# Starting every SBUF buffer of a whole number of 2,048 bytes at a multiple of 2,048

## The chip, the cores and the metric

The kernel runs on one core of a Trainium2 chip. The metric is the device time of one execution in microseconds (us). The core's engines run side by side and wait for each other by semaphores: TensorE (PE in the profile, with its weight loads shown apart as PEld), VectorE (DVE), ScalarE (ACT), GpSimd (POOL) and SyncE (SP), which here issues all DMAs. SBUF is the on-chip memory of 128 partitions; a buffer begins at the same byte offset in each of them, and this offset is what the change is about.

## The reference, cut to what matters

```python
# a first block on x and ctx_2048, both (64, 64, 256): four 1x1 convolutions over 64 channels, one softmax
A  = softmax(einsum('bct,bcs->bts', conv(Wn, inorm(x)), conv(Wm, inorm(ctx))))
x  = conv(Wo, einsum('bcs,bts->bct', conv(Wl, ctx), A)) + x
# then two layers of cross attention, 16 heads of 128, with one bias key and value per head
for i in (1, 2):
    h = layer_norm(x, ln_scale, ln_offset)                     # D = 256
    q, k, v = h @ wq + bq, ctx @ wk + bk, ctx @ wv + bv         # 256 -> 16 * 128
    w = softmax(q @ concat(k, bias_k).T / sqrt(128))            # 64 queries, 65 keys
    x = x + (w @ concat(v, bias_v)) @ wo + bo
# and a feed-forward block
x = x + gelu(layer_norm(x) @ w_fc1 + b_fc1) @ w_fc2 + b_fc2      # 256 -> 1024 -> 256
```

All is float32. There are 64 * 64 = 4,096 tokens.

## The kernel before

**Precision.** A float32 product with a 128-column stationary operand is made of three passes in the type fp32r: each operand is split into a part `hi` (rounded to fp32r) and a part `lo` (the rest), and `three` (L1055) issues hi*hi, hi*lo and lo*hi into the same PSUM bank. So weights stand in SBUF as `w_hi_q`, `w_lo_q` and so on, activations as `h_hi`, `h_lo` (the normalised x), `c_hi`, `c_lo` (the context) and `cx_hi`, `cx_lo` (the attention's result).

**Work.** The tokens are cut into 8 blocks of 512. A first stage (32 pairs of batch entries, names with `z_`) runs for about 220 us, in plain float32. Then come 2 layers * 8 blocks * 8 units = 128 units, counted by U: 4 heads of two pairs of batch entries in each. In a unit TensorE does, in this order, `logits` (L1147, 32 small matmuls), `values` of the unit before (L1162, 64 small ones), six projections (`project`, each six matmuls of 512 columns from L1059: V for the group, or Q and K for the next one), and `output` (L1178, 24 matmuls of 256 columns). At the end the feed-forward block takes the 8 blocks once more: `m_fc1` (again L1059, with `w_q`) and `m_fc2` (L1221, 96 matmuls of 256 columns for a block). TensorE's order is written out by hand; two PSUM banks `ps_pr` take turns under the projections by a plan made ahead (`bank_plan`). ScalarE evicts the projections and makes the `hi` parts, VectorE does the softmax and most `lo` parts, GpSimd the `lo` parts of weights and context. The probabilities are turned by 32x32 squares on VectorE and moved by eight DMAs from `s_sb` to `pt_sb` (L314) in each unit.

**Which operand is which.** In `e.matmul(out, a, b)` the operand `a` is the stationary one, which a weight load (LDWEIGHTS) brings into the array, and `b` is the moving one, which streams through. For Q and K (L1081, L1085) the weights are stationary and h or c moves; for V (L1090) c is stationary and the weights move; in `output` cx is stationary and `w_o` moves; in `m_fc2` the gelu's `g_hi`, `g_lo` are stationary and `w_q` moves. A stationary operand is 128 floats (512 bytes) of a partition, a moving one 2,048 or 1,024 bytes.

**Where the buffers lie.** `Space.put` (L122) hands out SBUF from the bottom, rounding each size up to 64 bytes; `build` asks for the buffers in a fixed order. A buffer given an address (`at`) overlays another one. The first free byte of the program, rounded to 64, is 16,512 = 8 * 2,048 + 128. The eight weight buffers of 16,384 bytes and `q_sb` (12,288) keep that remainder of 128; `k_sb` has 8,320 bytes, so `v_sb` begins at a remainder of 256; `s_sb` takes 2,080 bytes (2,112 as rounded), so all that follow, `cx_hi`, `cx_lo`, `h_hi`, `h_lo`, `c_hi`, `c_lo`, `x_st`, `kv_st` (4,096 each) and `pt_sb` (2,048), begin at a remainder of 320:

| buffer | begins at | remainder by 2,048 | remainder by 512 |
|---|---|---|---|
| w_hi_q (the others 16,384 further on each) | 16,512 | 128 | 128 |
| q_sb, k_sb | 147,584, 159,872 | 128 | 128 |
| v_sb, s_sb | 168,192, 176,384 | 256 | 256 |
| cx_hi | 178,496 | 320 | 320 |
| h_hi, c_hi | 186,688, 194,880 | 320 | 320 |
| pt_sb | 211,264 | 320 | 320 |
| g_hi, g_lo (over w_hi_k, w_lo_k) | 49,280, 65,664 | 128 | 128 |
| last_hi, last_lo (over w_lo_v) | 98,432, 102,528 | 128 | 128 |

The last two rows overlay weights that are no longer needed: `g_hi`, `g_lo` hold the gelu's result in the feed-forward block, and `last_hi`, `last_lo` take the place of `cx_hi`, `cx_lo` in the very last unit (L216). The 24 matmuls of that unit's `output` are otherwise the same as in every other unit of the group, with the same weights.

Of the kernel before, what the change touches and what calls it, by code (L numbers as in the profile page):

```python
# [115 lines left out]
class Space:  # L116
# [5 lines left out]
    def put(self, name, shape, dtype=F32, at=None):  # L122
        size = 4
        for n in shape[1:]:
            size *= n
        if at is None:
            at = self.at
            self.at += (size + 63) // 64 * 64
        t = self.nc.alloc_sbuf_tensor_at(name, shape, dtype, offset=at)
        t_at = at  # L130
        return t, t_at
# [1149 lines left out]
```

## Time and profile before

| | us |
|---|---|
| median of 3 runs | 2163.37 (2163.34 to 2167.91) |
| the profiled execution, its own time | 2167.36 |
| span of its profile | 2165.6 |
| TensorE busy | 2130.0 (98%) |
| VectorE, ScalarE, GpSimd busy | 1042.7, 1055.5, 263.1 |

The profiled execution lies 4.0 us above the median of the runs, within their spread; its span begins with the first instruction and ends with the last, and 1.8 us of its time lie outside. Matmul records are long (a record covers the pipeline, 0.39 us for 512 columns), and they overlap; how fast matmuls follow each other is read from their starts.

### The profile page before, as it was taken

The numbers are of one execution on the slowest core, as the hardware profiler recorded it, in microseconds if no ns is written. First come the engines' busy times: TensorE is split into PE (matmuls) and PEld (weight loads), VectorE is DVE, ScalarE is ACT, GpSimd is POOL, SyncE is SP. The second block draws the span as 40 slices with busy tenths as digits, with TensorE's granted clock in tenths as the row PEclk, the third lists the DMA queues.
The fourth block names the chain that finished last, engine by engine and source line by source line (L and its number), as shares of the span: only waits on it lengthen the run. The fifth ranks groups of instructions, "written<-read, shape, count | busy, mean of one in ns | idle before, by whom it ended". The sixth has DMA issues, their size and how long they took to land.

```text
span 2165.6 us, 51982 instructions
## 1 busy us (share of the span) xinstructions
PE 2130.0 (98%) x22347; PEld 1814.5 (84%) x22347; DVE 1042.7 (48%) x2124; ACT 1055.5 (49%) x1859; POOL 263.1 (12%) x278
## 2 busy tenths in 40 slices
PE   8999999999999999999999999999999999999999
PEld 6766788888888888888888888888888888888888
DVE  7997444344444444444454343434343434455563
ACT  6766554444444444444544444444444444445654
POOL 4452220000000000001231000000000000011110
PEclk9999999999999999999999999999999999999999
DMA  5422122222222222223422222212121212233432
GB/s 171 138 65 80 20 49 49 50 50 50 49 50 50 50 50 50 50 50 110 122 72 49 50 50 50 50 42 58 42 58 41 56 43 51 58 71 95 133 98 69
DMA packets 447695, 140.16 MB, mean 65 GB/s; under 512 B 383052, under 2 KB 432618, under 8 KB 447466
## 3 DMA queue, kind: packets, MB, share of 16 engines
q1 hardware_dynamic: 447466, 136.83, 25.9%
q8 instruction: 177, 2.90, 0.5%
q14 instruction: 52, 0.43, 0.1%
HBM read 73.83 MB, written 29.36 MB: 48 GB/s over the span
## 4 chain that ended last, share of the span: by engine, by line
PE 93%; DVE 4%; SPq 1%; ACT 1%; issue 1%; DMA 0%; POOL 0%; POOLq 0%; DVEq 0%; ACTq 0%
PE ps_pr L1059 53%; PE ps_o L1178 16%; PE ps_c L1162 6%; PE ps_l L1147 6%; PE ps_o L1221 4%; PE ps_l L1031 2%; PE ps_o L1051 1%; PE ps_c L1041 1%; DVE z_p L754 1%; SPq L314 1%; PE ps_pr L1109 1%; DVE z_nmx L746 1%; DVE g_lo L854 1%; PE ps_pr L1020 1%; PE ps_pr L1023 0%
## 5 line engine op out<-in xcount | busy, mean ns | idle before, releaser
L915 DVE TENSOR_REDUCE small<-ps_l 128x8 f32<-128x520 f32 x128 | 89.4, 699 | 649.0 <-PE ps_l L1147 649.0
L680 ACT ACTIVATE cx_hi<-ps_c 128x512 fp32r<-128x512 f32 x254 | 150.9, 594 | 475.8 <-PE ps_c L1162 475.8
L1178 PE MATMUL ps_o<-w_hi_o,cx_hi 128*128 128x256 f32 x1016 | 285.9, 281 | 0.0
L1178 PE MATMUL ps_o<-w_hi_o,cx_lo 128*128 128x256 f32 x1016 | 283.7, 279 | 0.0
L1178 PE MATMUL ps_o<-w_lo_o,cx_hi 128*128 128x256 f32 x1016 | 283.7, 279 | 0.0
L616 ACT ACTIVATE k_sb<-ps_pr,prm 128x512 f32<-128x512 f32 x256 | 176.5, 689 | 182.9 <-PE ps_pr L1059 182.9
L1059 PE MATMUL ps_pr<-h_hi,w_hi_q 128*128 128x512 f32 x640 | 259.7, 406 | 2.2 <-ACT g_raw L635 2.2
L1059 PE MATMUL ps_pr<-h_hi,w_lo_q 128*128 128x512 f32 x640 | 252.8, 395 | 0.0
L1059 PE MATMUL ps_pr<-h_lo,w_hi_q 128*128 128x512 f32 x640 | 252.5, 395 | 0.0
L612 ACT ACTIVATE q_sb<-ps_pr,prm 128x512 f32<-128x512 f32 x256 | 176.7, 690 | 144.4 <-PE ps_pr L1059 144.4
L620 ACT ACTIVATE v_sb<-ps_pr 128x512 f32<-128x512 f32 x256 | 153.1, 598 | 144.6 <-PE ps_pr L1059 144.6
L1059 PE MATMUL ps_pr<-w_hi_v,c_hi 128*128 128x512 f32 x512 | 207.3, 405 | 0.0
L1059 PE MATMUL ps_pr<-c_hi,w_hi_k 128*128 128x512 f32 x512 | 202.6, 396 | 0.0
L1059 PE MATMUL ps_pr<-c_lo,w_hi_k 128*128 128x512 f32 x512 | 202.5, 396 | 0.0
L1059 PE MATMUL ps_pr<-c_hi,w_lo_k 128*128 128x512 f32 x512 | 202.5, 395 | 0.0
L1059 PE MATMUL ps_pr<-w_lo_v,c_hi 128*128 128x512 f32 x512 | 201.4, 393 | 0.0
L1059 PE MATMUL ps_pr<-w_hi_v,c_lo 128*128 128x512 f32 x512 | 200.1, 391 | 0.0
L1178 PEld LDWEIGHTS ps_o<-w_hi_o,cx_hi 128*128 128x128 f32 x1016 | 190.6, 188 | 7.2 <-issue 2.1
L1178 PEld LDWEIGHTS ps_o<-w_lo_o,cx_hi 128*128 128x128 f32 x1016 | 190.7, 188 | 4.8
L1178 PEld LDWEIGHTS ps_o<-w_hi_o,cx_lo 128*128 128x128 f32 x1016 | 190.6, 188 | 0.0
L909 DVE TENSOR_TENSOR cx_lo<-ps_c,cx_hi 128x512 fp32r<-128x512 f32 x254 | 158.8, 664 | 0.0
L1162 PE MATMUL ps_c<-pt_sb,v_sb 64*64 64x64 f32 x8192 | 148.6, 221 | 1.4 <-DMA pt_sb<-s_sb 1.4
(155 smaller groups left out, 3698.9 us busy)
## 6 DMA issues: line engine op xcount, KB each, us to landing
pt_sb<-s_sb SPq DMA_DIRECT2D x1024, 32.0 KB, 2.0
x_st<-x_scratch SPq DMA_DIRECT2D x41, 512.0 KB, 3.9
x_turned<-x_st SPq DMA_DIRECT2D x68, 128.0 KB, 3.3
x_t<-x_turned SPq DMA_DIRECT2D x17, 512.0 KB, 3.8
ct_st<-ctx_t SPq DMA_DIRECT2D x16, 512.0 KB, 4.1
x_scratch<-x_st SPq DMA_DIRECT2D x16, 512.0 KB, 3.2
w_raw_q<-weights SPq DMA_DIRECT2D x12, 512.0 KB, 5.1
z_x<-x SPq DMA_DIRECT2D x32, 128.0 KB, 2.3
```

Of the source, the lines that this page charges most:

```text
L612: e.activation(q_sb[:, place(idx), :], ps_pr[bank][:], ACT.Identity, bias=parameter(0, layer)[:, head:head + 1]).then_inc(S.q_ev, 1)
L616: e.activation(k_sb[:, idx % HG, :, 0:Q], ps_pr[bank][:].rearrange("p (a c) -> p a c", c=Q), ACT.Identity, bias=parameter(1, layer)[:, hea ...
L620: e.activation(v_sb[:, idx % PAIRS, :], ps_pr[bank][:], ACT.Copy).then_inc(S.v_ev, 1)
L680: e.activation(by_batch(context(U)[0], b), ps_c[b][:].rearrange("p (s q) -> p s q", q=Q), ACT.Copy).then_inc(S.cxhi_done, 1)
L909: e.tensor_tensor(lo, ps_c[b][:].rearrange("p (s q) -> p s q", q=Q), hi.bitcast(F32), ALU.subtract).then_inc(S.cxlo_done, 1)
L915: e.reduce_max(four(mx), logits, AX.X).then_inc(S.max_done, 1)
L1031: ins = e.matmul(ps_l[:, b, 256 * tc:256 * tc + 256], z_mn[:, b, P * tc:P * tc + P], z_mm[:], start=True, stop=True)
L1059: ins = e.matmul(dst, a, b, start=(n == 0), stop=(n == len(terms) - 1))
L1147: ins = e.matmul(ps_l[64 * b:64 * b + 64, i, KEYS * j:KEYS * j + KEYS], q_sb[:, place(HG * n + j), t:t + Q], k_sb[:, j, 2 * (p0 + i) + b, ...
L1162: ins = e.matmul(ps_c[b][64 * c:64 * c + 64, o:o + Q], v_sb[r, p0 + i, k:k + 64], pt_sb[r, HG * i + hh, :], start=True, stop=True, skip_gr ...
L1178: ins = e.matmul(ps_o[ph][:, D * i:D * i + D], a[:, i, P * hh:P * hh + P], b[:, hg, D * hh:D * hh + D], start=(hg == 0 and i == 0 and hh = ...
L1221: ins = e.matmul(ps_o[p // 2][:, D * (p % 2):D * (p % 2) + D], g[:, j, t], w, start=(j == 0 and n == 0), stop=(j == FT - 1 and n == 2))
```

## The change

`Space.put` rounds the address up, where a size is a whole number of 2,048 bytes, to the next multiple of 2,048, and to a multiple of 64 otherwise. Before, it rounded sizes to 64.

```diff
         if at is None:
-            at = self.at
-            self.at += (size + 63) // 64 * 64
+            step = 2048 if size % 2048 == 0 else 64
+            at = (self.at + step - 1) // step * step
+            self.at = at + size
         t = self.nc.alloc_sbuf_tensor_at(name, shape, dtype, offset=at)
```

Worked out by this rule, the weights begin at 18,432, `q_sb` at 149,504, `k_sb` at 161,792 (directly behind `q_sb`), `v_sb` at 172,032, `s_sb` at 180,224, `cx_hi` at 184,320, `h_hi` at 192,512, `c_hi` at 200,704, `pt_sb` at 217,088 and `pbt_sb` at 221,184: a remainder of 0 by 2,048 in each of them, and in the overlays too. No instruction, semaphore, order, shape or DMA is added or taken away.

## Rows read from the trace of the kernel before

**Rows 1.** The page: engines' busy time, and TensorE's granted clock in 40 slices.

```profile
PE 2130.0 (98%) x22347; PEld 1814.5 (84%) x22347; DVE 1042.7 (48%) x2124; ACT 1055.5 (49%) x1859; POOL 263.1 (12%) x278
...
PEclk9999999999999999999999999999999999999999
```

**Rows 2.** The page: the chain that ended last, shares of the span by line.

```profile
PE ps_pr L1059 53%; PE ps_o L1178 16%; PE ps_c L1162 6%; PE ps_l L1147 6%; PE ps_o L1221 4%; PE ps_l L1031 2%; PE ps_o L1051 1%; PE ps_c L1041 1%; DVE z_p L754 1%; SPq L314 1%; PE ps_pr L1109 1%; DVE z_nmx L746 1%; DVE g_lo L854 1%; PE ps_pr L1020 1%; PE ps_pr L1023 0%
```

**Rows 3.** Groups of instructions: line, engine, operation, tiles, shapes, count | busy us, mean ns | idle before.

```profile
L1178 PE MATMUL ps_o<-w_hi_o,cx_hi 128*128 128x256 f32 x1016 | 285.9, 281 | 0.0
...
L1059 PE MATMUL ps_pr<-h_hi,w_hi_q 128*128 128x512 f32 x640 | 259.7, 406 | 2.2 <-ACT g_raw L635 2.2
...
L1059 PE MATMUL ps_pr<-w_hi_v,c_hi 128*128 128x512 f32 x512 | 207.3, 405 | 0.0
L1059 PE MATMUL ps_pr<-c_hi,w_hi_k 128*128 128x512 f32 x512 | 202.6, 396 | 0.0
...
L1221 PE MATMUL ps_o<-w_hi_q,g_hi 128*128 128x256 f32 x256 | 73.0, 285 | 5.5 <-DVE g_lo L854 3.8 <-issue 1.4
```

**Rows 4.** Timeline of TensorE, two projections: start us, duration us, what.

```profile
1202.39 0.40 PE L1059 MATMUL ps_pr<-c_hi,w_hi_k 128*128 128x512 f32 x1
...
1207.76 0.39 PE L1059 MATMUL ps_pr<-c_hi,w_lo_k 128*128 128x512 f32 x1
...
1214.09 0.40 PE L1059 MATMUL ps_pr<-w_hi_v,c_lo 128*128 128x512 f32 x1
...
1218.91 0.39 PE L1059 MATMUL ps_pr<-w_hi_v,c_lo 128*128 128x512 f32 x1
```

**Rows 5.** Timeline of TensorE, the last two units' output stages.

```profile
1973.71 0.28 PE L1178 MATMUL ps_o<-w_hi_o,cx_hi 128*128 128x256 f32 x1
...
1974.06 0.28 PE L1178 MATMUL ps_o<-w_hi_o,cx_hi 128*128 128x256 f32 x1
...
1974.41 0.28 PE L1178 MATMUL ps_o<-w_hi_o,cx_hi 128*128 128x256 f32 x1
...
1974.77 0.28 PE L1178 MATMUL ps_o<-w_hi_o,cx_hi 128*128 128x256 f32 x1
...
1976.06 0.28 PE L1178 MATMUL ps_o<-w_hi_o,cx_lo 128*128 128x256 f32 x1
...
1981.44 0.28 PE L1178 MATMUL ps_o<-w_hi_o,last_hi 128*128 128x256 f32 x1
...
1983.83 0.28 PE L1178 MATMUL ps_o<-w_hi_o,last_lo 128*128 128x256 f32 x1
```

**Rows 6.** Line L1178 alone, weight loads: duration ns min/median/max, first and last start.

```profile
L1178 PEld LDWEIGHTS ps_o<-w_hi_o,cx_hi x1016: 186/188/190, 239.8 to 1975.7; 128*128 128x128 f32 x170
...
L1178 PEld LDWEIGHTS ps_o<-w_hi_o,last_hi x8: 188/192/192, 1980.8 to 1983.5; 128*128 128x128 f32 x8
```

**Rows 7.** The chain in order of time, one of m_fc2's pieces: start us, us, what.

```profile
2031.68 11.51 PE ps_o L1221 x96
```

**Rows 8.** Groups: plain float32 matmuls with 17 stationary columns, issued eight at a time.

```profile
L1109 PE MATMUL ps_pr<-w_raw_o,lmat 128*17 128x256 f32 x64 | 15.2, 381 | 0.0
```

**Rows 9.** Timeline of VectorE and of SP's queue in one unit: start us, us.

```profile
1202.55 0.71 DVE L932 STREAM_TRANSPOSE s_sb<-s_sb 128x512 f32<-128x512 f32 x1
...
1203.29 5.16 SPq L314 DMA_DIRECT2D pt_sb<-s_sb  x8
```

**Rows 10.** Groups: the values stage and its wait, and one operation at two remainders.

```profile
L1162 PE MATMUL ps_c<-pt_sb,v_sb 64*64 64x64 f32 x8192 | 148.6, 221 | 1.4 <-DMA pt_sb<-s_sb 1.4
...
L812 DVE TENSOR_TENSOR h_lo<-h_raw,h_hi 128x1024 fp32r<-128x1024 f32 x17 | 20.8, 1226 | 103.2 <-ACT h_hi L650 103.2
...
L817 DVE TENSOR_TENSOR w_lo_q<-w_raw_q,w_hi_q 128x1024 fp32r<-128x1024 f32 x1 | 1.2, 1226 | 1.6 <-ACT w_hi_q L598 1.6
```

**Rows 11.** The page: DMA issues, KB each, median us from issue to landing.

```profile
pt_sb<-s_sb SPq DMA_DIRECT2D x1024, 32.0 KB, 2.0
```

**Rows 12.** Timeline of TensorE, values stage of the unit after Rows 9.

```profile
1212.43 1.16 PE L1162 MATMUL ps_c<-pt_sb,v_sb 64*64 64x64 f32 x64
```

## Prediction, made before the run

> **What bounds the kernel now.** I read the page first. TensorE is busy for 2130.0 of 2165.6 us, no other engine for half of that, and its granted clock is full (2.4 GHz) in all 40 slices [rows 1]. The chain that ended last says the same by line: L1059 (all projections and fc1) holds 53% of the span, L1178 (output) 16%, the two small stages L1162 and L1147 6% each, L1221 (fc2) 4% [rows 2]. So waits, DMAs and the other engines have almost nothing to give, and an address can matter in one way: if it changes how fast matmuls follow each other. The groups by line give the counts but not that pace, because records of neighbours overlap: 406 ns for one matmul of 512 columns is its latency [rows 3]. The pace stands in the timeline, as the distance of starts inside a run without a gap.
>
> For K, where weights are stationary at a remainder of 128 and c moves from 320, 24 matmuls begin between 1202.39 and 1207.76: 5.37 us / 23 = 233.5 ns. For V, c stationary at 320 and weights moving from 128, the third to the last of 24 begin between 1214.09 and 1218.91: 4.82 / 21 = 229.5 ns [rows 4]. Same shape, same chip, same unit pair: the two differ in where their operands lie, and by 4 ns.
>
> A sharper pair is in the last two units. Output of the last but one has cx stationary at 320, output of the last has `last_hi` and `last_lo` at 128, and both move the same `w_o` from 128. The fourth to the 24th begin 1973.71 to 1976.06 with cx, 2.35 / 20 = 117.5 ns, and 1981.44 to 1983.83 with last, 2.39 / 20 = 119.5 ns [rows 5]. The weight loads agree: median 188 ns in 1016 loads of cx_hi, 192 in the 8 of last_hi [rows 6]. m_fc2, where both operands lie at 128, takes 11.51 us for 96, or 119.9 ns [rows 7]. So where stationary and moving operand have the same remainder by 512, a matmul of 256 columns costs 2.0 to 2.4 ns more than where they are 192 bytes apart. After the change every such pair has the same remainder, 0.
>
> **The change part by part.** It issues nothing new, so all of it is pace.
>
> *Output.* 3 * 1016 = 3048 matmuls [rows 3] go from 117.5 to 119.5 (as in the last unit) or 119.9 (as m_fc2). I take the middle, 2.2 ns: 3048 * 2.2 = +6.7 us (ends 6.1 and 7.3). The last unit and m_fc2 have equal remainders already: 0.
>
> *V.* 3 * 512 = 1536 matmuls of 512 columns [rows 3], stationary at 320 and moving from 128, like output. No row shows this shape with equal remainders. If the cost goes with the weight load, of which each matmul has one, it is again 2.2 ns: +3.4 us. If it goes with the columns, it is 4.4 ns: +6.8 us. I take +3.4, because rows 6 show it in the load itself.
>
> *Q, K and fc1.* 3 * (640 + 512) = 3456 matmuls [rows 3] lie 192 bytes apart the other way round and run at 233.5. With equal remainders they could come down to what V then has, 229.5 + 2.2 = 231.7 (3456 * -1.8 = -6.2 us), or go up to twice m_fc2's pace, 239.8 (3456 * 6.3 = +21.8 us). I take 0, nearest to the row that there is of their own, and keep both ends.
>
> *The small float32 stages.* values moves `pt_sb` (320) over `v_sb` (256), logits uses `q_sb` and `k_sb`, both at 128; together they hold 12% of the chain, 260 us [rows 2]. If an address matters there as in output, 2.0 in 117.5 or 1.7%, that is 4.4 us of either sign. Logits keeps equal remainders, so I take 0. The first stage is plain float32 with equal remainders before and after: 0.
>
> *DMAs and the other engines.* In a unit VectorE turns the probabilities from 1202.55 on, and the eight DMAs to `pt_sb` are issued from 1203.29 for 5.16 us [rows 9]; with 2.0 us to landing [rows 11] they are there by about 1210.5, and values starts at 1212.43 [rows 12]. So transfers may become some 2 us slower at no cost; beyond that each unit waits, and 128 waits of 1 us would be 128 us. The only waits for them now sum to 1.4 us [rows 10], which is all a faster transfer can give back. A shift of a VectorE operand costs nothing in the row there is: the subtraction of 1,024 floats takes 1226 ns at a remainder of 320 (h) and at 128 (w_q) [rows 10], and these engines idle half the time under TensorE's cover [rows 1]. I put all of this at 0.
>
> Sum: 6.7 + 3.4 + 0 = +10.1 us. Its lower end is 6.1 + 3.4 - 6.2 = +3.3, its upper end 7.3 + 6.8 + 21.8 = +35.9. Against the profiled execution, 2167.4 us, that makes 2177.5; this one lies 4.0 above the median of the runs, so the median should go from 2163.4 to about 2173.5, +0.5%.
>
> On what a load costs the stream, the row shows that the place of the stationary operand alone moves the pace of output, 117.5 against 119.5 ns [rows 5]. The Trainium skill (TensorE: Matmul & The Clock Gate, Part 2, Step-by-step) says that TensorE has two independent read ports into SBUF and that loading the next weights takes no read bandwidth from the running matmul. By that rule placement is worth nothing and the time stays at 2163.4; the trace disagrees by those 2.0 ns.
>
> **The rivals.**
>
> *No change, 2163.4 us.* The two reads of TensorE would not disturb each other, and the 2 ns of the last unit would come from something else that is special there, or Q and K would win what output and V lose. For it: the effect rests on 24 matmuls and on m_fc2, which runs in another stage, and -2.9 ns on Q and K (10.1 us / 3456) cancel the sum, not far beyond the lower end of -1.8. Against it: the two output runs are 7 us apart, with the same weights, and the loads themselves are longer.
>
> *Faster.* TensorE is slower than it might be: the plain float32 matmuls of L1109 come eight at a time in 15.2 / 8 = 1.90 us, so (1.90 - 0.38) / 7 = 217 ns apart for 256 columns [rows 8]; if fp32r streams a column in half the time of plain float32, 512 columns could follow at 217 and 256 at 108.5. What stands above that might be a cost of rows that straddle a multiple of 2,048, as every 512-column moving row of the kernel does now. Were all of it to go, the gain is 16.5 * 3456 + 12.5 * 1536 + 9.0 * 3072 + 11.4 * 768 = 57 + 19 + 28 + 9 = 113 us, and the time 2050. Against it: in output the moving pieces of heads 0 and 2 lie from 128 to 1,152 and straddle nothing, those of heads 1 and 3 go from 1,152 to 2,176 and do; the heads' triples begin at 1973.71, 1974.06, 1974.41 and 1974.77, 0.35 or 0.36 us for each, whether it straddles or not [rows 5]. A small version: Q and K come down to V's present 229.5, -13.8 us, and with +10.1 from the others the time is 2159.7. It decides from -4.2 ns a matmul on.
>
> *Much slower, about 2190.* The cost goes with the columns and meets all 4992 matmuls of 512: +4.4 on V is 6.8, and +4.0 on Q and K (between 0 and 6.3) is 13.8; with output's 6.7 that is +27. For it: Q and K are already the slower of the two sorts, so nothing shows that they have a different limit. Against it: V against output, both at the same distance of 192, shows 112.0 ns for the further 256 columns (229.5 - 117.5), less than the first 256, so the load weighs more than the columns.
>
> **How the numbers follow.** A run of this kernel can be told from no change from about 0.2% on, 4.3 us. Slower by the sum as forecast, +4.3 to +20: 0.42. Much slower, beyond +20: 0.18. No change, within 4.3 either way: 0.20. Faster: 0.20, of it 0.08 small (down to 2150) and 0.12 large. So slower 0.60, same 0.20, faster 0.20. The predicted time is the sum's, 2173.5. The range takes in the small gain, no change, the sum and about two thirds of the much slower case: 2150 to 2192, which holds 0.08 + 0.20 + 0.42 + 0.12 = 0.82. Of the likeliest case alone it is 2167 to 2184.
>
> **What would show it.** Right: output's starts 119.5 to 120 ns apart in every unit, weight loads of cx_hi at 192 instead of 188, V at 231 to 234, Q and K near 233.5, m_fc2 still at 119.9, the granted clock still full, and no new wait for `pt_sb`. Wrong: output at 117.5 or less (then equal remainders are not what the last unit pays for); V or K well below 229 (then a multiple of 2,048 has a merit of its own, and the large gain is on); Q and K at 236 and more (then the columns pay); or a wait of values for `pt_sb` in most units (then transfers, not the pace, decide).

## The result, and the profile after

| | before | after |
|---|---|---|
| median of 4 runs, us | 2163.88 (2163.34 to 2167.91) | 2149.27 (2147.38 to 2151.18) |
| the profiled execution, us | 2167.36 | 2149.39 |
| its span, us | 2165.6 | 2147.6 |

The ratio is 0.9929, with a 95% interval from 0.9911 to 0.9946: the kernel is 0.7% faster, where 0.5% slower was forecast, and 0.7 us below the range's lower end. TensorE's busy time and shares on the page (busy us, share of the span; shares of the chain by line) answer to [rows 1, 2]; the change adds a line to the file, so L1060 is the old L1059, L1179 the old L1178 and so on:

```profile
PE 2111.7 (98%) x22347; PEld 1820.9 (85%) x22347; DVE 1041.1 (48%) x2124; ACT 1053.9 (49%) x1859; POOL 261.0 (12%) x278
...
PE ps_pr L1060 53%; PE ps_o L1179 17%; PE ps_c L1163 7%; PE ps_l L1148 6%; PE ps_o L1222 4%; PE ps_l L1032 2%; PE ps_o L1052 1%; PE ps_c L1042 1%; DVE z_p L755 1%; DVE g_lo L855 1%; PE ps_pr L1110 1%; DVE z_nmx L747 1%; PE ps_pr L1021 0%; PE ps_pr L1017 0%; PE ps_pr L1024 0%
```

TensorE is busy 18.3 us less and the span is 18.0 us shorter, with as many instructions: only pace has changed, as expected, but the other way. The starts in the timeline of TensorE after, as in [rows 4, 5] (start us, duration us, what):

```profile
1192.49 0.39 PE L1060 MATMUL ps_pr<-c_hi,w_hi_k 128*128 128x512 f32 x1
...
1197.70 0.39 PE L1060 MATMUL ps_pr<-c_hi,w_lo_k 128*128 128x512 f32 x1
...
1204.07 0.39 PE L1060 MATMUL ps_pr<-w_hi_v,c_lo 128*128 128x512 f32 x1
...
1208.85 0.39 PE L1060 MATMUL ps_pr<-w_hi_v,c_lo 128*128 128x512 f32 x1
...
1958.46 0.28 PE L1179 MATMUL ps_o<-w_hi_o,cx_hi 128*128 128x256 f32 x1
...
1960.85 0.28 PE L1179 MATMUL ps_o<-w_hi_o,cx_lo 128*128 128x256 f32 x1
...
1965.36 0.28 PE L1179 MATMUL ps_o<-w_hi_o,last_hi 128*128 128x256 f32 x1
...
1967.76 0.28 PE L1179 MATMUL ps_o<-w_hi_o,last_lo 128*128 128x256 f32 x1
```

K: 5.21 us over 23 intervals, 226.5 ns (233.5 before). V: 4.78 / 21 = 227.6 (229.5). Output with cx: 2.39 / 20 = 119.5 (117.5); with last: 2.40 / 20 = 120.0 (119.5). So what had 256 columns went as forecast, and what had 512 columns became faster. The weight loads too went as forecast (line L1179 alone: min/median/max in ns), 192 where 188 stood in [rows 6]:

```profile
L1179 PEld LDWEIGHTS ps_o<-w_hi_o,cx_hi x1016: 186/192/193, 238.3 to 1960.5; 128*128 128x128 f32 x170
```

The loads of the projections did not follow, though their operands too have equal remainders now. V's take 188 ns before and after (groups: count | busy us, mean ns | idle before):

```profile
L1059 PEld LDWEIGHTS ps_pr<-w_hi_v,c_lo 128*128 128x128 f32 x512 | 96.2, 188 | 21.3
...
L1060 PEld LDWEIGHTS ps_pr<-w_hi_v,c_lo 128*128 128x128 f32 x512 | 96.2, 188 | 20.6
```

The chain in order of time shows whole stages as pieces (start us, us, line, matmuls). Two units in the middle and one block's fc1, of the kernel before:

```profile
1213.59 8.51 PE ps_pr L1059 x36
1222.10 2.83 PE ps_o L1178 x24
...
1227.57 8.60 PE ps_pr L1059 x36
1236.17 2.82 PE ps_o L1178 x24
...
2043.19 11.22 PE ps_pr L1059 x48
```

and after, with one block's m_fc2, which answers to [rows 7]:

```profile
1203.57 8.38 PE ps_pr L1060 x36
1211.95 2.87 PE ps_o L1179 x24
...
1217.48 8.38 PE ps_pr L1060 x36
1225.86 2.87 PE ps_o L1179 x24
...
1981.69 10.91 PE ps_pr L1060 x48
1992.59 11.51 PE ps_o L1222 x96
```

Two units go from 22.76 to 22.50 us; 64 such pairs make -16.6 us, and seven further blocks of fc1 -0.31 each, -2.2. That is -18.8, against the -18.0 that the span shows. m_fc2, whose operands had equal remainders all along, keeps its 11.51 us.

The small stages have not moved: logits is busy for 147.6 us before and after, values for 148.6 and 148.7. The values stage waits for `pt_sb` for 0.9 us in all (1.4 in [rows 10]), in the group of its matmuls (busy us, mean ns | idle before):

```profile
L1163 PE MATMUL ps_c<-pt_sb,v_sb 64*64 64x64 f32 x8192 | 148.7, 221 | 0.9 <-DMA pt_sb<-s_sb 0.9
```

### The profile page after: what moved, and what is told of

Same layout as the page of the kernel before. It is cut to its first block, busy times and chain, and to the rows that moved or that the text cites. A ratio compares the mean times of both kernels' runs of the same rounds, so it can differ in the third digit from the quotient of the medians.

```text
span 2147.6 us, 51982 instructions
## 1 busy us (share of the span) xinstructions
PE 2111.7 (98%) x22347; PEld 1820.9 (85%) x22347; DVE 1041.1 (48%) x2124; ACT 1053.9 (49%) x1859; POOL 261.0 (12%) x278
## 4 chain that ended last, share of the span: by engine, by line
PE 94%; DVE 3%; ACT 1%; issue 1%; DMA 1%; SPq 0%; POOL 0%; POOLq 0%; ACTq 0%
PE ps_pr L1060 53%; PE ps_o L1179 17%; PE ps_c L1163 7%; PE ps_l L1148 6%; PE ps_o L1222 4%; PE ps_l L1032 2%; PE ps_o L1052 1%; PE ps_c L1042 1%; DVE z_p L755 1%; DVE g_lo L855 1%; PE ps_pr L1110 1%; DVE z_nmx L747 1%; PE ps_pr L1021 0%; PE ps_pr L1017 0%; PE ps_pr L1024 0%
## 5 line engine op out<-in xcount | busy, mean ns | idle before, releaser
L1179 PE MATMUL ps_o<-w_hi_o,cx_hi 128*128 128x256 f32 x1016 | 288.9, 284 | 0.0
L1179 PE MATMUL ps_o<-w_lo_o,cx_hi 128*128 128x256 f32 x1016 | 287.4, 283 | 0.0
L1179 PE MATMUL ps_o<-w_hi_o,cx_lo 128*128 128x256 f32 x1016 | 287.1, 283 | 0.0
L1060 PE MATMUL ps_pr<-h_hi,w_hi_q 128*128 128x512 f32 x640 | 257.6, 402 | 2.2 <-ACT g_raw L636 2.2
L1060 PE MATMUL ps_pr<-h_lo,w_hi_q 128*128 128x512 f32 x640 | 250.4, 391 | 0.0
L1060 PE MATMUL ps_pr<-h_hi,w_lo_q 128*128 128x512 f32 x640 | 249.5, 390 | 0.0
L1060 PE MATMUL ps_pr<-w_hi_v,c_hi 128*128 128x512 f32 x512 | 206.6, 404 | 0.0
L1179 PEld LDWEIGHTS ps_o<-w_hi_o,cx_hi 128*128 128x128 f32 x1016 | 194.5, 191 | 6.5 <-issue 2.1
L1060 PE MATMUL ps_pr<-w_lo_v,c_hi 128*128 128x512 f32 x512 | 200.0, 391 | 0.0
L1060 PE MATMUL ps_pr<-c_hi,w_hi_k 128*128 128x512 f32 x512 | 199.3, 389 | 0.0
L1060 PE MATMUL ps_pr<-c_hi,w_lo_k 128*128 128x512 f32 x512 | 199.2, 389 | 0.0
L1060 PE MATMUL ps_pr<-c_lo,w_hi_k 128*128 128x512 f32 x512 | 199.2, 389 | 0.0
L1060 PE MATMUL ps_pr<-w_hi_v,c_lo 128*128 128x512 f32 x512 | 199.2, 389 | 0.0
L1179 PEld LDWEIGHTS ps_o<-w_lo_o,cx_hi 128*128 128x128 f32 x1016 | 194.5, 191 | 4.0
L1179 PEld LDWEIGHTS ps_o<-w_hi_o,cx_lo 128*128 128x128 f32 x1016 | 194.4, 191 | 0.0
L1163 PE MATMUL ps_c<-pt_sb,v_sb 64*64 64x64 f32 x8192 | 148.7, 221 | 0.9 <-DMA pt_sb<-s_sb 0.9
```

Source lines behind the costliest of these rows:

```text
L1060: ins = e.matmul(dst, a, b, start=(n == 0), stop=(n == len(terms) - 1))
L1163: ins = e.matmul(ps_c[b][64 * c:64 * c + 64, o:o + Q], v_sb[r, p0 + i, k:k + 64], pt_sb[r, HG * i + hh, :], start=True, stop=True, skip_gr ...
L1179: ins = e.matmul(ps_o[ph][:, D * i:D * i + D], a[:, i, P * hh:P * hh + P], b[:, hg, D * hh:D * hh + D], start=(hg == 0 and i == 0 and hh = ...
```

## The experiments

All variants are the changed kernel with another rule for where a buffer begins; REST holds the remainders that differ from the default. A time without a range is that of one execution.

```diff
-            step = 2048 if size % 2048 == 0 else 64
-            at = (self.at + step - 1) // step * step
+            if size % 2048 == 0:
+                at = self.at + (REST.get(name, DEFAULT) - self.at) % MODULUS
+            else:
+                at = (self.at + 63) // 64 * 64
             self.at = at + size
```

A *pace* below is the mean of the intervals between starts of neighbouring matmuls of one kind over the whole trace, taken where two of the kind stand before and two behind, so that joints between stages are left out. It is a mean, and takes in the first intervals of a stage, over which the pace may still change. By that count K, V and output stood at 233.3, 229.3 and 117.7 ns before and at 226.7, 227.3 and 119.95 after; Q at 233.3 and 227.4. *Distance* is the remainder of the stationary operand less that of the moving one, by 512.

**Does a multiple of 2,048 matter, or the distance?** Theory D says that the distance sets the pace, theory S that a moving row which straddles a multiple of 2,048 costs time, so that beginning at one has a merit of its own. Four layouts on one chip, the kernel before beside them at 2165.5.

```diff
# e1_all128:            DEFAULT, MODULUS = 128, 2048; REST = {}
# e2_by512:             DEFAULT, MODULUS = 0, 512;    REST = {}
# e3_cx192:             DEFAULT, MODULUS = 0, 2048;   REST = {'cx_hi': 192, 'cx_lo': 192}
# e4_weights0_rest192:  DEFAULT, MODULUS = 0, 2048;   REST = 192 for cx, h, c (hi and lo), x_st, kv_st, pt_sb, pbt_sb
```

> All buffers of a whole number of 2,048 bytes begin at a remainder of 128 by 2,048: equal remainders as after the change, but every 512-column moving row straddles a multiple of 2,048. Theory D (the distance between stationary and moving operand sets the pace): as after the change, Q, K and V 226.7 ns apart, output 119.9, time 2149. Theory S (a moving row that begins at a multiple of 2,048 is faster): Q, K and V at about 229.5, as V with its moving rows at 128 before, output 119.9, time 2149 + 2.8 * 4992 / 1000 = 2163.

Measured: 2147.5 us; K 226.7, V 227.3, output 120.0 ns. Every 512-column moving row straddles a multiple of 2,048 here and none is slower. The chain's pieces are those of the kernel after, 8.38 and 2.87:

```profile
1202.14 8.38 PE ps_pr L1065 x36
1210.53 2.87 PE ps_o L1184 x24
```

> The change's rule with 512 in place of 2,048: weights at a remainder of 512 by 2,048, v at 1,024, cx, h and c at 1,536. Theory D with a period of 512: all as after the change, 226.7 and 119.9 ns, time 2149. Theory D with a longer period: K and Q differ from V (distances of 1,024 either way), so at least one of them is off 226.7. Theory S: moving rows of 2,048 bytes straddle, 229 to 233 ns, time 2160 or more.

Measured: 2149.2 us; K 226.7, V 227.3, output 119.95. A period of 512 does all that 2,048 does.

```profile
1203.22 8.38 PE ps_pr L1065 x36
1211.61 2.87 PE ps_o L1184 x24
```

> Weights at a remainder of 0, all activations (cx, h, c, pt) at 192: the distances of the kernel before, with moving weights at a multiple of 2,048. Theory D: as before the change, Q and K 233.5, V 229.5, output 117.5 ns, time about 2163. Theory S: V 226.7 (its moving weights do not straddle), Q and K 229 to 233.5, time 2150 to 2158.

Measured: 2166.8 us; K 233.3, V 229.3, output 117.8: the paces of the kernel before, at addresses of which the weights' are multiples of 2,048. Its pieces are those of before:

```profile
1212.25 8.51 PE ps_pr L1065 x36
1220.76 2.83 PE ps_o L1184 x24
...
1226.23 8.60 PE ps_pr L1065 x36
```

> After the change, with only cx_hi and cx_lo 192 bytes off (remainder 192, weights at 0). Both theories: Q, K and V stay at 226.7. Theory D: output goes back from 119.9 to 117.5 ns, 3048 * 2.3 = -7.0 us, time 2142. Should output's pace be set by where its moving w_o begins (0 after, 128 before), output stays at 119.9 and the time at 2149.

Measured: 2141.96 us (2141.06 to 2144.14), a ratio of 0.9893 to the kernel before, interval 0.9877 to 0.9910; K 226.7, V 227.4, output 117.8. Output's loss is taken back by moving the stationary operand alone, and the projections don't notice:

```profile
1202.13 8.38 PE ps_pr L1065 x36
1210.52 2.82 PE ps_o L1184 x24
```

These four leave theory D standing and end theory S.

**The distances one by one.** Each kernel takes several distances at once, one for each kind of matmul (MODULUS 512, DEFAULT 0):

```diff
# s1_scan: w_q 64,  w_k 128, w_v 256,            cx 64
# s2_scan: w_q 384, w_k 448, w_v 64,             cx 128
# s3_scan: w_q 256, w_k 32,  w_v 384,            cx 256
# s4_scan: w_q 480, w_k 320, w_v 320,            cx 320     (each hi and lo)
```

> Distances by 512 (stationary minus moving): Q and fc1 64, K 128, V 256, output 64, m_fc2 64. Known: 512 columns 226.7 ns at 0, 229.3 at 192, 233.3 at 320; 256 columns 119.9 at 0, 117.7 at 192. Theory D, if the pace changes evenly with the distance: Q 227.6, K 228.4, V 231.3, output and m_fc2 alike at 119.2. Rival R (what counts is which operand is off a multiple of 512, not the distance): V like K and Q, and m_fc2, whose both operands are off, unlike output.

> Distances: Q and fc1 384, K 448, V 448 (here with the moving weights off, in K with the stationary ones), output 128, m_fc2 64. Theory D: V and K alike to within 1 ns, m_fc2 as output had it at 64 in the scan before; evenly between the known points Q 231.1, K and V 228.9, output 118.4. Rival R: K and V differ by several ns.

> Distances: Q and fc1 256, K 32, V 128, output 256, m_fc2 288. Theory D: Q as V had it at 256 in the first scan, V as K had it at 128 there, each to within 1 ns; K at 32 about 227. Rival R: these pairs differ by several ns. Output at 256 is unknown: between 117 and 120 if it changes evenly.

> Distances: Q and fc1 480, K 320, V 192 (moving weights at 320, c at 0), output 320, m_fc2 352. Theory D: K 233.3 and V 229.3, as in the kernel before at the same distances with other addresses; Q at 480 about 227.8; output at 320 unknown. Rival R: K and V off those values by several ns.

Measured: 2158.5, 2152.7, 2170.2 and 2155.0 us (2164.0 before, on the same chip), with these paces in ns, the layouts above among them:

| distance | 512 columns | 256 columns |
|---|---|---|
| 0 | 226.7 (K after) | 119.95 (output after), 120.1 (m_fc2) |
| 32 | 233.3 (K, s3) | |
| 64 | 233.3 (Q, s1) | 117.1 (output, s1); 115.7, 114.4 (m_fc2, s1, s2) |
| 128 | 232.6 (K, s1), 232.4 (V, s3) | 119.0 (output, s2) |
| 192 | 229.3 (V, before), 229.5 (V, s4) | 117.7 (output, before) |
| 256 | 228.6 (V, s1), 229.4 (Q, s3) | 119.7 (output, s3) |
| 288 | | 118.4 (m_fc2, s3) |
| 320 | 233.3 (K, before and s4) | 113.9 (output, s4) |
| 352 | | 118.1 (m_fc2, s4) |
| 384 | 232.5 (Q, s2) | |
| 448 | 228.8 (K, s2), 229.2 (V, s2) | |
| 480 | 233.5 (Q, s4) | |

K and V at one distance agree within 0.6 ns in the three pairs of the table (0, 128 and 448), though K has the weights stationary and V the context: rival R falls. The pace does not change evenly: 32 bytes off zero cost as much as anything does, and with 512 columns the values repeat after 256 (64 and 320, 128 and 384, 192 and 448). 256 itself, 228.6 to 229.4, seems not to reach the 226.7 of 0, but that holds for the means alone. Taken one by one, V's intervals at either distance run from 224 to 240 ns at first, the one at the joint left out, and then stay at 226.7. At 0 (after) they do so behind five intervals, at 256 (s1) behind six or eleven, in 63 of V's 64 runs each. One run of V in s1, from the ninth of its 24 matmuls to the last:

```profile
1210.97 0.39 PE L1065 MATMUL ps_pr<-w_hi_v,c_lo 128*128 128x512 f32 x1
...
1214.37 0.39 PE L1065 MATMUL ps_pr<-w_hi_v,c_lo 128*128 128x512 f32 x1
```

That is 3.40 / 15 = 226.7 ns at distance 256. With 256 columns the means hide more. In each of the 127 units that use cx, the last nine intervals of output average 113.3 or 117.8 ns and nothing between, at distance 64 (s1: 113.3 in 21 units), 192 (before: 4) and 320 (s4: 113). The means of 117.1 at 64, 117.7 at 192 and 113.9 at 320 differ mainly by how many units took which. At 0 and at 256 (after, s3) all 127 units end at 120.0.

**Is it the columns, or the place in the kernel?** Q and K cut into halves of 256 columns, c at a remainder of 320 so that K's distance is 192 and V's 320:

```diff
-                    three(dst, [(cols("q", c, idx), (h_hi[:, c, :], h_lo[:, c, :])) for c in range(DC)]).then_inc(S.q_mm, 1)
+                    for t in (slice(0, 256), slice(256, 512)):
+                        ins = three(dst[:, t], [(cols("q", c, idx), (h_hi[:, c, t], h_lo[:, c, t])) for c in range(DC)])
+                    ins.then_inc(S.q_mm, 1)
# and K in the same way
```

> Q (distance 0) and K (distance 192) are made of matmuls of 256 columns, twice as many with a weight load each; fc1 stays at 512 columns and distance 0, V lies at 320. Theory C (the number of columns decides which distance is good): Q's halves at 120 ns as output at distance 0, K's at 117.7 as output at 192, so Q slower than K, the reverse of the order that they have with 512 columns (226.7 and 229.3). Theory P (the place in the kernel decides, projections like distance 0 and output does not): Q's halves faster than K's. Time: 2 * 2 * 119 - 2 * 227 = +22 ns for each pair of whole matmuls, some 1536 * 2 * 10 = +31 us, and V at 233.3 +9: 2149 + 40 = 2189.

Measured: 2182.9 us. In the timeline, from the fourth of Q's 24 to the last and from the fourth of K's 48 to the last:

```profile
1208.28 0.28 PE L1065 MATMUL ps_pr<-h_hi,w_hi_q 128*128 128x256 f32 x1
...
1210.67 0.28 PE L1065 MATMUL ps_pr<-h_hi,w_lo_q 128*128 128x256 f32 x1
...
1211.15 0.28 PE L1065 MATMUL ps_pr<-c_hi,w_hi_k 128*128 128x256 f32 x1
...
1216.33 0.28 PE L1065 MATMUL ps_pr<-c_hi,w_lo_k 128*128 128x256 f32 x1
```

Q at distance 0: 2.39 / 20 = 119.5 ns; K at 192: 5.18 / 44 = 117.7. Those are output's paces at these distances, and Q is now the slower one. Theory C holds: the number of columns decides which distance is good. V, at 512 columns and distance 320, runs at 233.3 as the table has it.

**Which matmul pays?** Only the low parts of w_q, w_k (64) and of cx (320) off, all else at 0 (MODULUS 512):

> All at remainder 0 by 512 but the low parts w_lo_q, w_lo_k (64) and cx_lo (320). In a group the stationary operands follow as hi, hi, lo. Theory N (the stream of a matmul is slowed by the load of the next one's weights): the interval from the second matmul's start to the third's is slow, 233 ns, in K, the other two 226.7; in output that same interval is the short one. Theory O (a matmul's own stationary operand counts): the interval from the third's start to the next group's first is the odd one. If distances have no part in it, all intervals in K alike.

Measured: 2155.2 us. In K the interval from the third's start (the one with w_lo_k) to the next group's first is 235.8 ns, the other two 228.4 and 229.2: theory O by the letter, for K. In output the three are 117.9, 117.5 and 118.4, with no odd one. The other two of K's are above 226.7 as well, so a late matmul shifts those behind it. Where inside an interval the stream really runs, a record's start doesn't tell, so which of the two reads holds up which stays open.

**Better layouts.** b1_best320 has w_k, w_v, c and cx at a remainder of 320 and w_q, h and w_o at 0 (MODULUS 512), b2_best64 the same with 64.

> Remainders by 512: w_q, h and w_o at 0, w_k, w_v, c and cx at 320. So Q, K, V and fc1 lie at distance 0 (226.7 to 227.4 ns), output and m_fc2 at 320. Theory D: output 113.9 ns as in the fourth scan, 3048 * (119.95 - 113.9) = -18.4 us against the kernel after the change, m_fc2 768 * (120.1 - 114) = -4.7 us, time 2149.3 - 23.1 = 2126. If output's 113.9 there came from the slow Q and K around it, output returns to 117 or more and the time to 2137 or more.

> The same with 64 in place of 320. If the pace repeats every 256 bytes, as 512 columns seem to show (64 and 320 both 233.3, 128 and 384 both 232.4, 192 and 448 both 229), all is as with 320: output 113.9, time 2126. If output's 117.1 at 64 and 113.9 at 320 in the scans are a true difference, output 117.1 here, 3048 * 3.2 = 9.8 us later, time 2136.

Measured: b1 2143.1 us (2141.82 to 2145.95), ratio 0.9895, interval 0.9878 to 0.9911; b2 2140.0. Neither comes to a time that theory D had by itself (2126 for b1, 2126 or 2136 for b2), in two ways. First, Q, K and V lie at distance 0, and still K stands at 228.6 and V at 228.0, where they had 226.7 and 227.3 after the change. Behind Q, whose operands both begin at 0, K with both of its at 320 needs ten intervals to come to the pace of that distance; after the change, where all begin at 0, it has it at once. K's first, twelfth and last start in one unit of b1:

```profile
1191.42 0.39 PE L1065 MATMUL ps_pr<-c_hi,w_hi_k 128*128 128x512 f32 x1
...
1193.95 0.39 PE L1065 MATMUL ps_pr<-c_hi,w_lo_k 128*128 128x512 f32 x1
...
1196.67 0.39 PE L1065 MATMUL ps_pr<-c_hi,w_lo_k 128*128 128x512 f32 x1
```

2.53 / 11 = 230.0 ns, then 2.72 / 12 = 226.7. Second, output stands at 117.6 in both: at the same distance of 320 output took 2.73 us a unit in s4 and takes 2.83 here. The pieces of s4, where the projections were slow:

```profile
1207.62 8.50 PE ps_pr L1065 x36
1216.12 2.73 PE ps_o L1184 x24
```

and of b1, where they are fast:

```profile
1188.63 8.43 PE ps_pr L1065 x36
1197.50 2.83 PE ps_o L1184 x24
```

These two layouts differ in more places than the projections. But b1 by itself, at one and the same place of cx and w_o, holds both paces. The fourth and the last start of output, in a unit behind the plain float32 matmuls of L1115 (the L1109 of [rows 8]) and in one straight behind Q:

```profile
1114.88 0.28 PE L1184 MATMUL ps_o<-w_hi_o,cx_hi 128*128 128x256 f32 x1
...
1117.15 0.28 PE L1184 MATMUL ps_o<-w_hi_o,cx_lo 128*128 128x256 f32 x1
...
1211.10 0.28 PE L1184 MATMUL ps_o<-w_hi_o,cx_hi 128*128 128x256 f32 x1
...
1213.46 0.28 PE L1184 MATMUL ps_o<-w_hi_o,cx_lo 128*128 128x256 f32 x1
```

2.27 / 20 = 113.5 ns and 2.36 / 20 = 118.0. So what ran just before is part of the pace: it can put a stage on one of two. What in it decides is not shown. Of the five units behind L1115, four took the fast pace in b1 and two in s4; and a kernel with one slow projection ahead of output was not tried. 64 and 320 agree here (117.6 both).

f1_fan gives the four groups of output four distances behind fast projections, by padding the rows of w_o:

```diff
+REST = {'w_hi_o': 0, 'w_lo_o': 0, 'cx_hi': 224, 'cx_lo': 224}
...
-        w_hi[n], w_at[n] = sp.put("w_hi_" + n, [P, GROUPS, PIECE], F32R)
+        w_hi[n], w_at[n] = sp.put("w_hi_" + n, [P, GROUPS, PIECE + 16 * (n == "o")], F32R)
... (w_lo and w_raw in the same way; what fills them leaves the padding out)
```

> As with equal remainders by 512, but cx at 224 and the four groups of w_o 64 bytes further apart each (16 floats of padding in a group's row), so that output's distance is 224, 160, 96 and 32 for groups 0 to 3, each behind Q, K and V at distance 0. Theory D alone: each group has a pace of its own by its distance, between 113 and 120, Q, K and V stay at 226.7 to 227.4. Theory L (the pace locks to one of two levels, 113.3 or 120 ns, or stays between them, by the distance and by where the run before left off): groups stand at 113.3, 117.7 or 120; if one stands at 113.3 behind Q and K at 226.7, a kernel with that distance in all groups gains (119.95 - 113.3) * 3048 = 20 us against the kernel after the change.

Measured: 2143.2 us; 116.7 ns at 224, 119.9 at 160, 117.35 at 96, 118.3 at 32. At these four distances theory L falls: each has its own mean, and no level of 113.3. Of 64, 192 and 320 it is right that a stage ends on one of two levels, as counted above. The best of the four as a whole kernel, with cx_hi and cx_lo at 224 and all else at 0 (MODULUS 2048):

> The kernel after the change with cx_hi and cx_lo at a remainder of 224, nothing else moved: Q, K, V and fc1 stay at 226.7 to 227.4 ns, output in all four groups at 116.7 as group 0 of the fan had it, 3048 * (119.95 - 116.7) = -9.9 us against the kernel after the change, time 2139.4, 2.6 below the version with 192. If the fan's mean over a group hid a slow settling, output stands at 117.5 and the time at 2142.

Measured: 2142.8 us (2142.54 to 2143.38), ratio 0.9900, interval 0.9883 to 0.9917. Output stands at 116.7 in all four groups, 2.80 us a unit:

```profile
1213.88 8.39 PE ps_pr L1065 x36
1222.27 2.80 PE ps_o L1184 x24
```

Q is at 228.0 and V at 227.8 against 227.4 and 227.3 after, so part of the gain goes back. The span, 2140.8 us, is 6.8 below that of the kernel after, not 9.9, and the time cannot be told from the version with 192. All three versions that spare output (e3, b1, b3) end at 0.989 to 0.990, with intervals that lie just below that of the change (e3, b1) or overlap it a little (b3).

## Why the prediction was wrong

*What bounds the kernel* was right: only pace moved, and the sum over paces explains the span.

*Output* was right in sign and size: +6.7 us forecast; 117.7 to 119.95 ns on 3048 matmuls is +6.9. The forecast read one unit with cx; four of the 127 stood at 113.3 already then, too few to matter.

*V* failed in sign: +3.4 forecast; 229.3 to 227.3 on 1536 is -3.1. The term was taken from the weight load, which was to be longer at equal remainders. V's loads kept their 188 ns, and the pace fell; so the load was no guide for this shape.

*Q, K and fc1* is the step that decides. It was put at 0 with ends of -6.2 and +21.8; Q and fc1 went from 233.3 to 227.4 on 1920 matmuls, -11.3 us, and K from 233.3 to 226.7 on 1536, -10.1: together -21.4, more than three times the lower end. The sum by paces, 6.9 - 3.1 - 21.4 = -17.6, is the span's -18.0. The lower end had been built from V's present pace plus output's loss, which carried a result of 256 columns over to 512. The runs show in its place that the same distance answers in opposite ways: 0 is the worst that output has here (119.95) and the best for 512 columns (226.7), and h1_halves shows it on Q and K themselves. The trace before held no 512-column matmul with equal remainders; the prediction said so, and still bounded it too narrowly.

*The other stages and DMAs* were right at 0: m_fc2 unchanged, waits for `pt_sb` 0.9 us in all.

*The rivals.* No change is refuted by the interval; of its two ways, that Q and K win what the others lose had Q and K's direction right. Faster had the right sign with a mechanism that is wrong: a row that straddles a multiple of 2,048 costs nothing (e1_all128), and V and K below 229, which the forecast named as the sign of a merit of 2,048, are had without it; in its small version it had Q and K fall to 229.5, and they fell further. Much slower needed the columns to pay for equal remainders; they gain by them.

On the rule of the Trainium skill (TensorE: Matmul & The Clock Gate, Part 2, Step-by-step) that loading weights takes no read bandwidth from a running matmul: the runs disagree with what the prediction drew from it, for placement alone moves 512 columns from 226.7 to 233.3 ns and back (e1_all128, e4_weights0_rest192).

What stays open: why the number of columns turns the answer round, and what in the work before a stage decides how long it takes to settle and, at 256 columns, on which of two paces. That the two reads of TensorE, weights and stream, get in each other's way in SBUF fits all runs, but was argued and not shown.

## What to carry to other kernels

When matmuls bound a kernel, read their pace from the starts in the timeline, kind by kind, and compare kinds of the same shape: a difference of 2% is the hint that the placement of their operands counts. Look at the intervals in their order before you take a mean, for a mean can mix a settled pace with its beginning, or two paces with each other. What counts is the distance between stationary and moving operand, not a round address: for 512 columns of fp32r, equal remainders by 512 were best (256 bytes off is as good once settled), for 256 columns behind them 192 or 224 bytes off, so give each pair its own offset rather than one alignment to all; and let projections that follow each other begin at the same remainder: in b1 they don't, and K loses 2 ns a matmul by it. And don't carry a measured pace over to another number of columns: bound it from both sides by the widest difference seen for that shape, or measure it.

## What the runs showed of the hardware

- At a full granted clock an fp32r matmul of 512 columns follows the one before after 226.7 to 233.5 ns in the mean, and one of 256 columns after 113.9 to 120.1, by where their operands lie in SBUF and by what ran just before.
- Offsets of 32 bytes count (226.7 at distance 0, 233.3 at 32), and with 512 columns the effect repeats after 256 bytes (0 and 256: 226.7 once settled; 64 and 320: 233.3; 128 and 384: 232.5; 192 and 448: 229).
- The pace also depends on what ran before. With 512 columns a stage at distance 0 has 226.7 ns at once (K, after) or only behind ten intervals (K, b1). With 256 columns at distances 64, 192 and 320 a stage ends at 113.3 or at 117.8 ns, both of them in one kernel at one place (b1); at 0 and 256 it ends at 120.0.
